# Windowed attention block: the remainder of the transposed probabilities through TensorE and ScalarE in every second step instead of every fourth

## The chip, the core and the metric

The kernel runs on one core of one Trainium2 chip. The metric is the device time of one execution in microseconds (us). A profiled execution gives, beside its own time, the start and length of the instructions of TensorE (PE, its weight loads PEld), VectorE (DVE), ScalarE (ACT), GpSimd (POOL) and the DMA queues.

## The reference, cut to what matters

```python
h = _layernorm(x, axis=-1) * (1 + ca) + sa                     # x: [2, 2048, 256]
x = x + ga * _L0_attn_ref(h, Wq, Wk, Wv, Wo)
h = _layernorm(x, axis=-1) * (1 + cb) + sb
x = x + gb * _L0_ffn_ref(h, ...)                               # shared expert + best of 8 experts
...
# attention: 16 heads of 16, window 128; a chunk of 128 queries sees its own and the previous 128 keys
scores = einsum('bhcid,bhcjd->bhcij', qc, k2) / sqrt(D)        # band mask: j in [i+1, i+128]
attn = softmax(where(valid, scores, -inf))
out = einsum('bhcij,bhcjd->bhcid', attn, v2)
```

## The kernel before, in words

The program has three stages: the projections (up to about 110 us), the attention (to about 436 us), and the experts (to the end). The change is in the attention.

**Tiling.** The 4096 tokens are 32 chunks of 128 tokens (two batches of 16 chunks). The 16 heads are four quads, so there are 128 quads; quad n belongs to chunk n // 4. `steps()` (L586) numbers the steps k, with k = 4c + p. Nothing plans the order: each engine's function (`pool` L689, `scalar` L761, `vector` L856, `tensor` L1114) is one list over k, and semaphores tie the lists together. An engine takes its list strictly in order. Below, "quad 3" means the quads with n % 4 = 3, "place 0" the steps with k % 4 = 0.

**The way of one quad.** TensorE makes the scores of own and previous keys (`scores`, L1133) in one of two PSUM areas. VectorE joins them where the band changes over (`join`, L862) and takes the negated row maximum (`row_max`, L867). ScalarE takes the exponentials (`exps`, L770, four instructions). TensorE transposes them into PSUM (`transpose_probs`, L1148). ScalarE copies the result to float16 (L800, the high part). The low part, that is the transposed value minus the high part, is made in one of two ways:

- by VectorE, `low` (L872): it reads PSUM and the high part and writes the difference to SBUF;
- by TensorE and ScalarE, where `rest_on_pe(n)` (L597) holds: `leave_rest` (L1151) transposes the same probabilities into the bank again, this time accumulating (four instructions, L1155), and adds minus the high part with one matmul of 512 columns (L1157), so that the remainder is left in PSUM; ScalarE copies it (L803).

`rests(n)` (L602) counts the quads up to n that go the second way; the waits that need "the low part of quad n" use it to choose the semaphore and the count.

GpSimd then makes from both parts those for the previous keys (`select_prev`, L701), and TensorE weighs the values with all four (`weigh`, L1179 to L1184, 24 small matmuls). VectorE sums parts out of PSUM and takes the inverse of the sums (`sum_parts`, L880 and L882), after quads 1 and 3 of a chunk; the next quad's `weigh` waits for that, since it writes the same bank. GpSimd divides (`divide`, L744), TensorE transposes the result (L1189, att), ScalarE copies it (L835), TensorE projects it (L1195), VectorE adds it to x (L887) and takes the statistics (L891, L896). GpSimd makes the inverse deviation (L711 to L724), ScalarE normalises (L807), GpSimd modulates (`modulate`, L733 and L735), TensorE transposes (L1189, h), ScalarE copies (L828). These come at most once or twice a chunk, each at a fixed place.

**The order around the change.** At step k TensorE takes: `transpose_probs(k)`, `leave_rest(k - 1)` where that quad goes that way, at place 3 the gate logits (L1195, wg_sb), `weigh(k - 2)`, at place 0 the projection, at place 2 the transposes of h, `scores(k + 3)`, at place 3 the transposes of att. ScalarE takes `exps(k + 1)`, the high part of quad k, then L803 of quad k - 1 where it applies, then at place 0 L807, at place 2 L828, at place 3 the logits (L832) and att (L835). VectorE takes `sum_parts` (places 0 and 2), `low(k - 1)` where it applies, `join(k + 2)`, `row_max(k + 2)`, and its once-a-chunk work. GpSimd takes `select_prev(k - 1)`, then at places 0 and 2 `divide`, at place 1 `modulate`, at place 2 the first and at place 3 the rest of the inverse deviation.

Three waits use the way that a quad goes: `select_prev(n)` waits for its low part; `transpose_probs(n)` waits for the low part of quad n - 2, whose bank it writes; `exps(n)` waits until quad n - 3's `leave_rest` has read the probabilities that it overwrites.

Chunks 3 to 6 have two instructions more (L824 on ScalarE, L903 on VectorE). The quads of chunks 0 and 16, the first of each batch, have two mask matmuls each (L1128, 512 columns). From step 120 to 131 ScalarE and VectorE also split the shared expert's weights (L813, L1066).

Of the kernel before, what the change touches and what calls it, by code (L numbers as in the profile page):

```python
# [51 lines left out]
QUADS = H // 4  # L52
# [491 lines left out]
def attend(nc, g, dram, t, p_sems):  # L544
# [52 lines left out]
    def rest_on_pe(n):  # L597


        return n % QUADS == 1  # L600

    def rests(n):  # L602


        return (n + QUADS - 1) // QUADS

    def turned():

# [80 lines left out]
    def pool(pool):  # L689
        OWN = 9  # L690

        def select_prev(n):

            slot = n % RING
            if rest_on_pe(n):
                pool.wait_ge(s["act_lo_done"], rests(n))
            else:
                pool.wait_ge(s["dve_lo_done"], n + 1 - rests(n))
            at_least(pool, s["pv_done"], n - 2)
            at_least(pool, s["prev_done"], n)  # L700
            nc.gpsimd.affine_select(  # L701
                out=pt_prev[:, slot].rearrange("p s h t -> p (s h) t"),
                in_=pt[:, slot].rearrange("p s h t -> p (s h) t"),
                compare_op=ALU.is_gt, fill=0.0, base=0, pattern=[[0, 8], [-1, P]],
                channel_multiplier=1).then_inc(s["prev_done"], 1)
# [55 lines left out]
    def scalar(act):  # L761
        def exps(n):

            slot = n % RING
            act.wait_ge(s["max_ready"], n + 1)
            at_least(act, s["p_transposed"], n - 2)
            at_least(act, s["rest_left"], rests(n - 3))
            own, _ = quad(n)
            for i in range(4):
                ins = nc.scalar.activation(probs[:, slot, i], own[:, i], ACT.Exp, bias=neg_max[:, slot, i:i + 1])  # L770
            ins.then_inc(s["exp_done"], 1)
# [20 lines left out]
        for k, c, p in steps():  # L792
# [8 lines left out]
            if live(k - 1) and rest_on_pe(k - 1):  # L801
                act.wait_ge(s["rest_left"], rests(k - 1))
                nc.scalar.activation(flat(pt[:, (k - 1) % RING, 1]), pt_ps[:, 1], ACT.Copy).then_inc(s["act_lo_done"], 1)  # L803
# [52 lines left out]
    def vector(dve):  # L856
# [189 lines left out]
        for k, c, p in steps():  # L1046
# [4 lines left out]
            if live(k - 1) and not rest_on_pe(k - 1):  # L1051
                low(k - 1)
# [759 lines left out]
```

## Time and profile before

| | |
|---|---|
| median of 3 runs | 1103.75 us (1101.56 to 1105.39) |
| the profiled execution: its time, its span | 1103.47 us, 1101.9 us |
| PE busy | 1028.4 us (93%) |
| PE weight loads busy | 956.4 us (87%) |
| DVE busy | 786.1 us (71%) |
| ACT busy | 599.2 us (54%) |
| POOL busy | 539.7 us (49%) |
| mean granted TensorE clock | 0.983 |

The span is from the first to the last instruction; the time has 1.6 us around it. A busy share over the whole span mixes the stages: VectorE's 71% is 97% inside the attention. A matmul's end is modelled by the profiler, and neighbours overlap, so for TensorE the distance from one start to the next says what an instruction takes of the engine. The same holds on the other engines, where an instruction's start often lies before its predecessor's end.

### The profile page before, as it was taken

What the parts mean: (1) busy time and instruction counts of PE and PEld (TensorE: products, weight loads), DVE (VectorE), ACT (ScalarE), POOL (GpSimd) and SP (SyncE); (2) the same over time, 40 slices, a digit from 0 to 9 for tenths busy, and PEclk for the clock granted to TensorE, in tenths of its full rate; (3) what the DMA queues carried; (4) which work ended last, traced back from release to release, by engine and by line L of the source; (5) the groups of instructions that cost most, each with busy time, mean ns of one, the idle gap of its engine ahead of it and who ended that gap; (6) DMA issues with size and microseconds to landing.
All of it is one profiled execution on the core that took longest, in us unless ns stands there. A gap on an engine that the chain in (4) does not pass through costs nothing.

```text
span 1101.9 us, 29880 instructions
## 1 busy us (share of the span) xinstructions
PE 1028.4 (93%) x10693; PEld 956.4 (87%) x10694; DVE 786.1 (71%) x1738; ACT 599.2 (54%) x1617; POOL 539.7 (49%) x1046
## 2 busy tenths in 40 slices
PE   4889798999999997888999999999999999999995
PEld 4887576777777776888999999999999999999995
DVE  5997899999899998456654544447577766757553
ACT  3665578888788887422533333335355554635332
POOL 5664278888788887500010000033556555456442
PEclk9999899999999998998999999999999999999998
DMA  5999745455775550040140001014143244141110
GB/s 163 312 312 299 230 124 149 139 162 162 224 198 158 159 153 26 25 153 21 40 144 30 29 30 40 30 40 154 50 152 130 82 160 162 48 162 40 54 44 29
DMA packets 137632, 132.59 MB, mean 120 GB/s; under 512 B 9904, under 2 KB 126640, under 8 KB 137520
## 3 DMA queue, kind: packets, MB, share of 16 engines
q1 hardware_dynamic: 125856, 92.84, 27.8%
q0 software_dynamic: 11664, 38.28, 9.8%
q8 instruction: 68, 1.11, 0.4%
q14 instruction: 44, 0.36, 0.1%
HBM read 89.66 MB, written 41.42 MB: 119 GB/s over the span
## 4 chain that ended last, share of the span: by engine, by line
PE 66%; POOL 11%; DVE 10%; issue 7%; ACT 5%; DMA 0%; POOLq 0%; DVEq 0%; ACTq 0%
PE s_ps L514 12%; PE s_ps L515 12%; PE s_ps L516 12%; POOL pt_prev L701 5%; PE pt_ps L1564 3%; PE pt_ps L1566 3%; PE pt_ps L1565 3%; PE pt_ps L1243 3%; PE pt_ps L1245 3%; PE pt_ps L1244 3%; DVE s_ps L862 3%; PE rows_ps L1195 2%; DVE neg_max L867 2%; ACT probs L770 2%; PE s_ps L1133 2%
## 5 line engine op out<-in xcount | busy, mean ns | idle before, releaser
L514 PE MATMUL s_ps<-s_h_hi,w_lo 128*128 128x256 f32 x1152 | 323.8, 281 | 1.5 <-issue 1.2
L515 PE MATMUL s_ps<-s_h_lo,w_hi 128*128 128x256 f32 x1152 | 322.1, 280 | 0.0
L516 PE MATMUL s_ps<-s_h_hi,w_hi 128*128 128x256 f32 x1152 | 321.5, 279 | 0.0
L514 PEld LDWEIGHTS s_ps<-s_h_hi,w_lo 128*128 128x128 f32 x1152 | 217.3, 189 | 2.1 <-issue 2.1
L515 PEld LDWEIGHTS s_ps<-s_h_lo,w_hi 128*128 128x128 f32 x1152 | 216.9, 188 | 0.1
L516 PEld LDWEIGHTS s_ps<-s_h_hi,w_hi 128*128 128x128 f32 x1152 | 216.6, 188 | 0.0
L143 POOL TENSOR_TENSOR scrap<-scrap 128x1 f32<-128x1 f32 x130 | 41.5, 326 | 310.0 <-DVE s_h_lo L909 159.5
L701 POOL TENSOR_SCALAR_AFFINE_SELECT pt_prev<-pt 128x1024 f16<-128x1024 f16 x128 | 142.3, 1112 | 53.4 <-DVE pt L872 26.7
L770 ACT ACTIVATE probs<-s_ps,neg_max 128x128 f32<-128x128 f32 x512 | 145.7, 371 | 18.7 <-DVE neg_max L867 17.4
L1474 ACT ACTIVATE gelu<-s_ps 128x256 f32<-128x256 f32 x160 | 61.0, 382 | 172.3 <-PE s_ps L516 170.7
L818 ACT ACTIVATE gelu<-s_ps 128x256 f32<-128x256 f32 x128 | 49.2, 384 | 186.1 <-PE s_ps L516 186.0
L921 DVE TENSOR_TENSOR a<-gelu,s_ps 128x256 f32<-128x256 f32 x128 | 53.9, 421 | 133.3 <-ACT gelu L818 132.1
L1503 DVE TENSOR_TENSOR a<-gelu,s_ps 128x256 f32<-128x256 f32 x160 | 66.9, 418 | 75.0 <-ACT gelu L1474 75.0
L1179 PE MATMUL o_ps<-v_win,pt 128*128 128x49 bf16 x512 | 82.9, 186 | 21.1 <-DVE inverse_sums L882 13.3
L862 DVE COPY_PREDICATED s_ps<-pick,s_ps 128x512 f32<-128x512 uint32 x128 | 87.6, 684 | 13.0 <-PE s_ps L1133 12.5
L867 DVE TENSOR_REDUCE neg_max<-s_ps 128x4 f32<-128x512 f32 x128 | 88.5, 691 | 4.4
L1564 PE MATMUL pt_ps<-w_hi,a_lo 128*128 128x256 f32 x320 | 91.2, 285 | 0.0
L1566 PE MATMUL pt_ps<-w_hi,a_hi 128*128 128x256 f32 x320 | 89.4, 279 | 0.0
L1565 PE MATMUL pt_ps<-w_lo,a_hi 128*128 128x256 f32 x320 | 89.4, 279 | 0.0
L1179 PEld LDWEIGHTS o_ps<-v_win,pt 128*128 128x128 f16 x512 | 52.1, 102 | 39.9 <-issue 22.3
L1148 PE MATMUL pt_ps<-ident,probs 128*128 128x128 f32 x512 | 84.4, 289 | 1.6 <-DVE pt L872 1.6
L1180 PE MATMUL o_ps<-v_win,pt 128*128 128x49 bf16 x512 | 82.4, 185 | 0.0
(245 smaller groups left out, 3189.9 us busy)
## 6 DMA issues: line engine op xcount, KB each, us to landing
w_raw_next<-in_W POOLq DMA_DIRECT2D x21, 1024.0 KB
qk_scratch<-qk_hilo SPq DMA_DIRECT2D x16, 1024.0 KB, 4.5
q_stack<-qk_scratch SPq DMA_DIRECT2D x128, 128.0 KB, 2.9
k_stack<-qk_scratch SPq DMA_DIRECT2D x128, 128.0 KB, 2.9
v_scratch<-v_rows SPq DMA_DIRECT2D x16, 400.0 KB, 2.8
v_win<-v_scratch SPq DMA_DIRECT2D x32, 200.0 KB, 3.3
x_res<-in_x SPq DMA_DIRECT2D x16, 256.0 KB, 3.0
h_rows_scratch<-h SPq DMA_DIRECT2D x32, 128.0 KB, 2.7
```

The lines of the kernel that those rows point to most:

```text
L514: nc.tensor.matmul(out, l_lo, r_hi, start=(i == 0), stop=False)
L515: nc.tensor.matmul(out, l_hi, r_lo, start=False, stop=False)
L516: last = nc.tensor.matmul(out, l_hi, r_hi, start=False, stop=(i == n - 1))
L701: nc.gpsimd.affine_select(out=pt_prev[:, slot].rearrange("p s h t -> p (s h) t"), in_=pt[:, slot].rearrange("p s h t -> p (s h) t"), compa ...
L770: ins = nc.scalar.activation(probs[:, slot, i], own[:, i], ACT.Exp, bias=neg_max[:, slot, i:i + 1])
L862: nc.vector.copy_predicated(own, pick, prev).then_inc(s["joined_ready"], 1)
L867: nc.vector.tensor_reduce(neg_max[:, n % RING, :], quad(n)[0], AX.X, ALU.max, negate=True).then_inc(s["max_ready"], 1)
L1148: ins = nc.tensor.transpose(pt_ps[:, n % 2, i * P:(i + 1) * P], probs[:, n % RING, i], g.ident[:])
L1179: nc.tensor.matmul(out, pt[:, slot, 1, i], own, start=True, stop=False)
L1564: nc.tensor.matmul(out, a_lo[:, k, cols], w_hi, start=(k == 0), stop=False)
L1565: nc.tensor.matmul(out, a_hi[:, k, cols], w_lo, start=False, stop=False)
L1566: ins = nc.tensor.matmul(out, a_hi[:, k, cols], w_hi, start=False, stop=(k == KF - 1))
```

## The change

Where the second way was taken by the quads with n % 4 = 1, it is now taken by all odd quads, that is by quads 1 and 3 of each chunk. The count follows.

```diff
     def rest_on_pe(n):
...
-        return n % QUADS == 1
+        return n % 2 == 1
...
     def rests(n):
...
-        return (n + QUADS - 1) // QUADS
+        return (n + 1) // 2
```

With the change, 32 quads more go through `leave_rest` and L803, and 32 instructions L872 are gone. `leave_rest` and L803 use bank 1 of `pt_ps`, which is the bank of every odd quad. The added instructions stand at place 0: `leave_rest(k - 1)` on TensorE between the transposes of quad 0 and `weigh` of quad 2, L803 on ScalarE between the high part of quad 0 and L807.

ScalarE over one chunk in the middle of the attention, from the high part of quad 0 to that of the next chunk (`L800`: high part, `L803`: remainder of a quad that goes through TensorE). Before:

```order
L800 ACTIVATE pt<-pt_ps 128x512
L807 ACTIVATE xn<-x_res,minus_mean,rstd 128x256
L770 ACTIVATE probs<-s_ps,neg_max 128x128 x4
L800 ACTIVATE pt<-pt_ps 128x512
L770 ACTIVATE probs<-s_ps,neg_max 128x128 x4
L800 ACTIVATE pt<-pt_ps 128x512
L803 ACTIVATE pt<-pt_ps 128x512
L828 ACTIVATE h_t<-rows_ps 128x256
L770 ACTIVATE probs<-s_ps,neg_max 128x128 x4
L800 ACTIVATE pt<-pt_ps 128x512
L832 ACTIVATE logits<-rows_ps 128x8
L835 ACTIVATE att_t<-rows_ps 128x256
```

With the change, from the end of the chunk before on:

```order
L835 ACTIVATE att_t<-rows_ps 128x256
L770 ACTIVATE probs<-s_ps,neg_max 128x128 x4
L800 ACTIVATE pt<-pt_ps 128x512
L803 ACTIVATE pt<-pt_ps 128x512
L807 ACTIVATE xn<-x_res,minus_mean,rstd 128x256
L770 ACTIVATE probs<-s_ps,neg_max 128x128 x4
L800 ACTIVATE pt<-pt_ps 128x512
L770 ACTIVATE probs<-s_ps,neg_max 128x128 x4
L800 ACTIVATE pt<-pt_ps 128x512
L803 ACTIVATE pt<-pt_ps 128x512
L828 ACTIVATE h_t<-rows_ps 128x256
```

A second L803 stands now between the high part of quad 0 and L807; nothing else moved.

TensorE at place 0 of the same chunk, with the transposes of att just ahead of it. Before:

```order
L1133 MATMUL s_ps<-k_stack,q_stack 128x256 x4
L1189 MATMUL rows_ps<-ident,att 128x128 x2
L1148 MATMUL pt_ps<-ident,probs 128x128 x4
L1179 MATMUL o_ps<-v_win,pt 128x49
L1180 MATMUL o_ps<-v_win,pt 128x49
```

With the change:

```order
L1133 MATMUL s_ps<-k_stack,q_stack 128x256 x4
L1189 MATMUL rows_ps<-ident,att 128x128 x2
L1148 MATMUL pt_ps<-ident,probs 128x128 x4
L1155 MATMUL pt_ps<-ident,probs 128x128 x4
L1157 MATMUL pt_ps<-pt,minus_ident 128x512
L1179 MATMUL o_ps<-v_win,pt 128x49
L1180 MATMUL o_ps<-v_win,pt 128x49
```

The four transposes and the matmul of quad 3 stand now between the transposes of quad 0 and the weighing of quad 2.

## Rows read from the trace of the kernel before

**Rows 1.** Busy time by stretch, chunks 7 to 13: engines, clock, DMA share, GB/s

```profile
200.00:262.00 62.00, 59.91 (x942) 48.36 (x940) 59.97 (x124) 52.22 (x163) 55.05 (x115) 1.00 0.59 164
```

**Rows 2.** L1157 in three stretches of 20 us: durations in ns, first and last start

```profile
L1157 PE MATMUL pt_ps<-pt,minus_ident x2: 379/379/379, 255.4 to 265.0; 128*128 128x512 f16 x2
...
L1157 PE MATMUL pt_ps<-pt,minus_ident x2: 379/379/379, 176.6 to 187.2; 128*128 128x512 f16 x2
...
L1157 PE MATMUL pt_ps<-pt,minus_ident x2: 379/379/379, 275.6 to 287.4; 128*128 128x512 f16 x2
```

**Rows 3.** Timeline of POOL: start, us, line, operation, idle before and its releaser

```profile
249.49 1.20 POOL L701 TENSOR_SCALAR_AFFINE_SELECT pt_prev<-pt 128x1024 f16<-128x1024 f16 x1
...
252.14 1.09 POOL L701 TENSOR_SCALAR_AFFINE_SELECT pt_prev<-pt 128x1024 f16<-128x1024 f16 x1
...
255.43 0.72 POOL L735 TENSOR_TENSOR h<-xn,shift_b 128x256 f32<-128x256 f32 x1
256.60 1.09 POOL L701 TENSOR_SCALAR_AFFINE_SELECT pt_prev<-pt 128x1024 f16<-128x1024 f16 x1 [0.45 <-ACT pt L803]
...
259.07 1.20 POOL L701 TENSOR_SCALAR_AFFINE_SELECT pt_prev<-pt 128x1024 f16<-128x1024 f16 x1
...
261.72 1.09 POOL L701 TENSOR_SCALAR_AFFINE_SELECT pt_prev<-pt 128x1024 f16<-128x1024 f16 x1
```

**Rows 4.** Timeline of PE, the same chunk

```profile
250.74 0.20 PE L1179 MATMUL o_ps<-v_win,pt 128*128 128x49 bf16 x1 [0.20 <-POOL pt_prev L701]
...
252.40 0.51 PE L1133 MATMUL s_ps<-k_stack,q_stack 64*128 64x256 f32 x4
...
254.95 0.60 PE L1155 MATMUL pt_ps<-ident,probs 128*128 128x128 f32 x4
255.39 0.38 PE L1157 MATMUL pt_ps<-pt,minus_ident 128*128 128x512 f16 x1
...
255.89 0.18 PE L1179 MATMUL o_ps<-v_win,pt 128*128 128x49 bf16 x1
...
256.49 0.42 PE L1189 MATMUL rows_ps<-ident,h 128*128 128x128 f32 x2
...
259.26 0.44 PE L1189 MATMUL rows_ps<-ident,att 128*128 128x128 f32 x2
259.54 0.60 PE L1148 MATMUL pt_ps<-ident,probs 128*128 128x128 f32 x4
260.33 0.20 PE L1179 MATMUL o_ps<-v_win,pt 128*128 128x49 bf16 x1 [0.19 <-POOL pt_prev L701]
```

**Rows 5.** Timeline of DVE, the same chunk

```profile
250.24 0.64 DVE L872 TENSOR_TENSOR pt<-pt_ps,pt 128x512 f16<-128x512 f32 x1
250.79 0.68 DVE L862 COPY_PREDICATED s_ps<-pick,s_ps 128x512 f32<-128x512 uint32 x1
...
252.95 0.69 DVE L862 COPY_PREDICATED s_ps<-pick,s_ps 128x512 f32<-128x512 uint32 x1 [0.15 <-PE s_ps L1133]
253.68 0.69 DVE L867 TENSOR_REDUCE neg_max<-s_ps 128x4 f32<-128x512 f32 x1
...
255.54 0.20 DVE L882 RECIPROCAL inverse_sums<-o_ps 128x8 f32<-128x8 f32 x1
```

**Rows 6.** Timeline of ACT, the same chunk

```profile
254.41 1.14 ACT L770 ACTIVATE probs<-s_ps,neg_max 128x128 f32<-128x128 f32 x4
255.43 0.62 ACT L800 ACTIVATE pt<-pt_ps 128x512 f16<-128x512 f32 x1
255.90 0.62 ACT L803 ACTIVATE pt<-pt_ps 128x512 f16<-128x512 f32 x1
...
261.02 0.62 ACT L800 ACTIVATE pt<-pt_ps 128x512 f16<-128x512 f32 x1
```

**Rows 7.** Timeline of PE, in chunk 16

```profile
275.58 0.38 PE L1157 MATMUL pt_ps<-pt,minus_ident 128*128 128x512 f16 x1
275.80 0.19 PE L1179 MATMUL o_ps<-v_win,pt 128*128 128x49 bf16 x1
```

**Rows 8.** Waits of PE, 160 to 200 us (chunks 3 to 6): us in total, times, longest

```profile
PE o_ps L1179 <- DVE inverse_sums L882: 5.4, 8, 1.2
```

## The prediction

> **What bounds the kernel now.** I read the busy times by stretch first, then the distances between the matmuls L1157 (one a chunk), then the chain of waits, and last the timelines of the four engines over one chunk.
>
> From 200 to 262 us the busy times say little by themselves: PE 59.91 of 62 us (97%), VectorE 59.97 (97%), GpSimd 55.05 (89%), ScalarE 52.22 (84%) [rows 1]. Each of the first two could be the bound. The attention repeats with great regularity: L1157 comes every 9.58 us (255.4 to 265.0 us) in 20 of the chunks, every 10.6 us in chunks 3 to 6, and 10.6 and 11.8 us after the last at chunk 16 and 17 [rows 2]. The question is what closes in 9.58 us.
>
> The chain of waits closes so: the selection of quad 2 starts on GpSimd at 249.49 us [rows 3]; it releases `weigh` at 250.74, after which TensorE projects and starts the scores of quad 3 at 252.40 [rows 4]; these release the join at 252.95 and, behind it, the maximum at 253.68 [rows 5]; the exponentials start at 254.41, the high part of quad 2 at 255.43, the remainder of quad 1 (L803) at 255.90 [rows 6]; this releases the selection of quad 1 at 256.60, and GpSimd comes without idle time to the selection of quad 2 at 259.07 [rows 3]. That is 9.58 us after the start. I call it the **old circle**. It goes over all four engines, and none of them is full: GpSimd idles 0.45 us a chunk ahead of the selection of quad 1 [rows 3]; VectorE waits 0.15 us for the scores [rows 5]; TensorE waits 0.30 us ahead of the `weigh` at 260.33 (0.79 us after L1148's start, where such transposes take 0.49) [rows 4].
>
> **What leaves VectorE.** One L872 a chunk. It takes 0.55 us of the queue (250.24 to the next start at 250.79 [rows 5]). It is not in the old circle, and VectorE's next instruction in the circle, the join of quad 3, already waits for TensorE. So in the 20 regular chunks it is worth nothing: cover is TensorE's scores. In chunks 3 to 6 it is different. There TensorE idles 5.4 us for VectorE's inverse sums [rows 8], VectorE is full, and a chunk takes 10.6 us [rows 2]; the gain is 0.55 us each, to 10.05, since the other circles (below) stay under that: 4 x 0.55 = **2.2 us gained**.
>
> **What TensorE gets.** From the start of L1155 (254.95) over L1157 (255.39) to the next `weigh` (255.89) are 0.94 us [rows 4]. But that `weigh` also needs the inverse sums, whose instruction ends at 255.54 + 0.20 = 255.74 us [rows 5], just ahead of it. Where that is not late, in chunk 16, the `weigh` starts 0.22 us after L1157 (275.58 to 275.80 [rows 7]) in place of 0.50. So `leave_rest` takes 0.44 + 0.22 = 0.66 us; 0.94 is the upper bound. I take 0.66, since the row of chunk 16 is the only one with the wait away. The Trainium skill, "TensorE: Matmul & The Clock Gate", section "Back-to-back issue gap", has a matmul of N columns followed after N / 2.4 + 2.5 ns, an estimated 216 ns at 512 columns. Rows 7 agree with it, the ordinary rows (0.50) do not; by the page the time is the forecast below, by the ordinary rows that of the first rival.
>
> TensorE's own round is then 9.58 - 0.30 - 0.28 = 9.00 us without waits, and 9.00 + 0.66 = **9.66 us** with the change. At the place in question, `weigh` of quad 2 could start at 259.54 + 0.49 + 0.66 = 260.69 in place of 260.33 us: 0.36 us late by the old clock. That reaches the old circle, but as the circle over TensorE it closes: `weigh` of quad 1, scores, att, quad 0, `leave_rest` (0.69 + 0.44 + 0.28 + 0.49 + 0.66, the first three from the same timeline), `weigh` of quad 2 to the next scores 1.66, from there to L803 3.50, to the selection 0.70, and 1.14 to `weigh` of quad 1: 9.56 us, below the rest.
>
> **What ScalarE gets, and the new circle.** One L803 more at place 0. It takes 0.47 us of the queue and releases GpSimd 0.70 us after its start (255.43, 255.90, 256.60 [rows 6, 3]). Queued behind it is only L807, which has idle time ahead of it. But the selection of quad 3, which waited for VectorE (L872, done by 250.88) and so started when GpSimd was free, at 252.14 and 261.72 [rows 3], now waits for it. By the old clock the high part of quad 0 starts at 261.02 [rows 6], L803 at 261.49, the selection at 262.19: **0.47 us late**. Who waits for that selection: GpSimd goes on to `divide`, the selection of quad 0 and `modulate`, all without idle time, until 255.43 + 0.72 = 256.15 us [rows 3]; with 0.05 us for the semaphore TensorE could transpose h at 256.20, and does so at 256.49 [rows 4]. So there is 0.28 us of slack. From there TensorE runs without a wait to the transposes of att at 259.26 [rows 4], and 1.76 us later comes the high part of quad 0 at 261.02 [rows 6]. This closes a circle that was not there before: 252.14 to 262.19, less the slack: 10.05 - 0.28 = **9.77 us**. It is the longest of all; the chunk goes from 9.58 to 9.77, 0.19 us more.
>
> **The sum.** Regular chunks: 20 x 0.19 = +3.8 us. Chunks 16 and 17: the masks fill TensorE there, so it pays up to the whole 0.66 us in each; I take 0.3 for the first and 0.66 for the second, +0.9. Chunks 3 to 6: -2.2. At the start (chunks 0 to 2) and in the last two chunks, VectorE has extra work and is near full; each L872 less may give up to 0.55 us, each `leave_rest` may cost 0.66; bounds -2 and +2, I take 0. The experts are untouched. Sum: +2.5 us on the profiled execution's 1103.5 (0.3 below the median of the runs shown): **1106.0 us**.
>
> **The rivals.** 0.3% (3.3 us) is about what a measurement of this kernel tells from no change; the forecast lies just inside it.
>
> *TensorE pays 0.94 us.* If the 0.50 us behind L1157 belong to it and not to the inverse sums, TensorE's round is 9.58 - 0.30 + 0.94 = 10.22 us. Then 20 x 0.64 = 12.8, the masks 1.6, chunks 3 to 6 give 4 x (10.6 - 10.22) = 1.5 back: +12.9, **1116 us**. For it: all regular chunks show 0.94. Against: rows 7, and the inverse sums that end 0.15 us before. Chance 0.13.
>
> *VectorE was the bound (the other side).* VectorE is 97% busy [rows 1]; if the gap of 0.45 us before the selection of quad 1 goes back to its queue, a shorter queue closes it, and GpSimd's full round of 9.58 - 0.45 = 9.13 us is next: 20 x -0.45 = -9.0, chunks 3 to 6 another -2.2: **1092 us**. It decides at the join of quad 3: it must wait for VectorE's queue, not for the scores. Against it stands the wait of 0.15 us there [rows 5]. The Trainium skill, "Perfetto Trace Analysis", section "Identifying the Most-Contended Engine", judges TensorE by the busy share of its weight loads, here 48.36 of 62 us or 78% [rows 1], and the other engines by theirs. By that rule VectorE is the most contended engine, and this time is the rule's. Chance 0.08.
>
> *The copy is hidden after all.* If the slack ahead of h is 0.47 us or more (a semaphore or a copy that is shorter here than in my rows), the old circle stays: 1103.5 - 2.2 + 0.9, **1102 us**, and down to 1100 with gains at both ends. It also covers that the change does little because the circles shift about. Chance 0.19, a sixth of it below 0.3%.
>
> *The forecast* has 0.60; its own range is 1103 to 1110, since a semaphore more or less in the new circle moves 20 chunks by 0.05 to 0.1 us each, and half of it lies above the 0.3%.
>
> **How the numbers follow.** Faster: 0.08 + 0.03 = 0.11. Slower: 0.13 + 0.30 = 0.43. Same: 0.46. The range from 1100 to 1114 us takes in the hidden copy and the forecast with their unknown ends, and leaves out VectorE's rival and most of TensorE's.
>
> **What the profile after should show.** L1157 twice a chunk, L1157 and L803 64 times each, L872 64 times in place of 96. In the regular chunks a period near 9.77 us. GpSimd idle ahead of two selections a chunk, both released by L803: some 0.3 us ahead of quad 3. VectorE's busy share in the stretch down to about 90% with longer waits for the scores; TensorE waits for little. Chunks 3 to 6 at about 10.05 us. A period of 10.2 with TensorE never waiting would show the first rival, one below 9.5 the second, 9.58 the third. The forecast is wrong if the `weigh` behind the added L1157 starts more than 0.3 us after it with its inputs ready, or if the selection of quad 3 isn't released by L803.

## The result and the profile after

| | before | after |
|---|---|---|
| median | 1103.95 us (1101.56 to 1105.39, 4 runs) | 1113.66 us (1111.66 to 1114.54, 4 runs) |
| the profiled execution's span | 1101.9 us | 1112.9 us |
| PE busy | 1028.4 us | 1049.7 us |
| DVE busy | 786.1 us | 769.9 us |
| ACT busy | 599.2 us | 612.7 us |

The ratio is 1.0075, with a 95% interval of 1.0054 to 1.0097: slower by 6 to 11 us, where 2.5 us were forecast. The busy time by stretch, one engine after the other with its instructions, then clock, DMA share and GB/s, over the stretch of [rows 1]:

```profile
200.00:262.00 62.00, 61.88 (x942) 50.22 (x941) 55.46 (x115) 53.46 (x165) 53.05 (x106) 1.00 0.56 156
```

TensorE has gone from 59.91 to 61.88 of 62 us, VectorE from 59.97 to 55.46 (89%). The start of one instruction a chunk, `v_minus` (L1038 on VectorE), gives the chunk's period. All periods below are distances between its starts. Chunk by chunk:

| chunks | before | after | difference |
|---|---|---|---|
| 0 to 2 (118.12 to 149.28; 120.88 to 151.71) | 31.16 | 30.83 | -0.33 |
| 3 to 6, each | 10.53, 10.65, 10.65, 10.66 | 10.51, 10.60, 10.61, 10.60 | -0.17 in all |
| 20 regular, each | 9.58 | 9.86 | +5.8 in all |
| the two with masks | 11.06, 11.36 | 11.42, 12.02 | +1.02 |
| 7 and the last | 9.71, 12.97 | 9.65, 13.08 | +0.05 |

That is 6.4 us. The distance from the first start to the last has grown by 7.9; the other 1.5 us is one stall of TensorE in a single chunk (chunk 18), for which the profile shows no releaser:

```profile
308.12 0.18 PE L1184 MATMUL o_ps<-v_minus,pt_prev 128*128 128x48 bf16 x1
309.63 0.20 PE L1179 MATMUL o_ps<-v_win,pt 128*128 128x49 bf16 x1 [1.33 <-issue]
```

The span's growth of 11.0 us also has 2.8 us from an attention that began later, at 120.88 instead of 118.12 us, ahead of any instruction that changed. Some 2 us of that arise between 105 and 117 us, where TensorE's granted clock fell. The stretch from 112 to 116 us, after the change and then before it (the third number from the end is the clock, as a share of full speed):

```profile
112.00:116.00 4.00, 4.00 (x8) 1.90 (x8) 2.20 (x4) 1.14 (x4) 0.00 (x0) 0.58 1.07 378
```

```profile
112.00:116.00 4.00, 4.00 (x12) 1.61 (x10) 1.14 (x2) 2.19 (x9) 0.00 (x0) 1.00 1.04 337
```

A mean of 0.58 is the lower of the two levels (1.2 and not 2.4 GHz) for most of the 4 us; in the 4 us ahead TensorE had been busy for 3.00, against 3.45 before. In the kernel before the clock fell later, to 0.74 from 120 to 124 us.

The late start and the stall do not look like plain scatter. Over the twelve profiles of this study the start lies at 118.3 to 121.2 us (mean 120.2) in the seven kernels with the change or half of it, and at 117.5 to 118.7 (mean 118.0) in the five without. A stall of 0.40 to 1.33 us marked "issue" stands in chunk 18 in five of those seven, and in none of the five. Why they go with the change was not tested. What the change does to the circles of a chunk is the 6.4 us by periods, which lie inside the interval of the ratio.

**The circle that sets 9.86 us.** The timeline of TensorE over one chunk (start, duration, engine, line; the small matmuls of each `weigh` but its first left out):

```profile
243.42 0.44 PE L1189 MATMUL rows_ps<-ident,att 128*128 128x128 f32 x2
243.70 0.60 PE L1148 MATMUL pt_ps<-ident,probs 128*128 128x128 f32 x4
244.13 0.60 PE L1155 MATMUL pt_ps<-ident,probs 128*128 128x128 f32 x4
244.57 0.38 PE L1157 MATMUL pt_ps<-pt,minus_ident 128*128 128x512 f16 x1
244.79 0.19 PE L1179 MATMUL o_ps<-v_win,pt 128*128 128x49 bf16 x1
...
246.43 0.51 PE L1133 MATMUL s_ps<-k_stack,q_stack 64*128 64x256 f32 x4
...
249.57 0.38 PE L1157 MATMUL pt_ps<-pt,minus_ident 128*128 128x512 f16 x1
249.91 0.18 PE L1179 MATMUL o_ps<-v_win,pt 128*128 128x49 bf16 x1
...
250.51 0.42 PE L1189 MATMUL rows_ps<-ident,h 128*128 128x128 f32 x2
...
253.28 0.44 PE L1189 MATMUL rows_ps<-ident,att 128*128 128x128 f32 x2
253.56 0.60 PE L1148 MATMUL pt_ps<-ident,probs 128*128 128x128 f32 x4
```

And VectorE between the scores of quad 3 (246.43) and the `weigh` of quad 0 (249.91):

```profile
246.98 0.69 DVE L862 COPY_PREDICATED s_ps<-pick,s_ps 128x512 f32<-128x512 uint32 x1 [0.46 <-PE s_ps L1133]
247.71 0.69 DVE L867 TENSOR_REDUCE neg_max<-s_ps 128x4 f32<-128x512 f32 x1
248.32 0.41 DVE L887 TENSOR_TENSOR x_res<-rows_ps,x_res 128x256 f32<-128x256 f32 x1
248.77 0.43 DVE L891 BATCH_NORM_STATS2 stats<-x_res 128x6 f32<-128x256 f32 x1
249.11 0.54 DVE L880 TENSOR_REDUCE att_raw<-o_ps 128x128 f32<-128x384 f32 x1
249.57 0.20 DVE L882 RECIPROCAL inverse_sums<-o_ps 128x8 f32<-128x8 f32 x1
```

The scores of quad 3 release the join, which VectorE had waited 0.46 us for. Its list then runs without a gap to the inverse sums, which release `weigh` of quad 0 at 249.91, 3.48 us after the scores. From there TensorE's own list runs to the next scores of quad 3: 3.37 us to the transposes of att (253.28), 0.28 to those of quad 0, 1.09 over them and the added `leave_rest` to `weigh` of quad 2 (243.70 to 244.79), and 1.64 to the scores (244.79 to 246.43). 3.48 + 3.37 + 0.28 + 1.09 + 1.64 = **9.86 us**. I call it the **circle over the sums**. Of it the kernel before had 3.49 (252.40 to 255.89), 3.37 and 0.28 by the same ends [rows 4], 0.49 for the transposes without the wait behind them, and 1.65 (260.33 to the next scores at 261.98): 9.28 us, 0.30 below the period, hidden by the old circle.

The circle that was forecast exists too, but second. GpSimd and ScalarE in the same chunk:

```profile
245.65 0.63 ACT L803 ACTIVATE pt<-pt_ps 128x512 f16<-128x512 f32 x1
```

```profile
246.36 1.09 POOL L701 TENSOR_SCALAR_AFFINE_SELECT pt_prev<-pt 128x1024 f16<-128x1024 f16 x1 [0.42 <-ACT pt L803]
...
249.64 0.73 POOL L735 TENSOR_TENSOR h<-xn,shift_b 128x256 f32<-128x256 f32 x1
250.66 1.09 POOL L701 TENSOR_SCALAR_AFFINE_SELECT pt_prev<-pt 128x1024 f16<-128x1024 f16 x1 [0.29 <-ACT pt L803]
```

The selection of quad 3 waits for the added L803, as forecast. But `modulate` ends at 249.64 + 0.73 = 250.37, and TensorE transposes h only at 250.51: 0.14 us later. The semaphore takes 0.05 of it, as the sums first will show (256.36 to 256.41), so 0.09 us are slack. This circle would close at 9.77 us.

### The profile page after: what moved, and what is told of

Its sections match the earlier page's. It is cut to its first block, busy times and chain, and to the rows that moved or that the text cites. A ratio compares the mean times of both kernels' runs of the same rounds, so it can differ in the third digit from the quotient of the medians.

```text
span 1112.9 us, 30200 instructions
## 1 busy us (share of the span) xinstructions
PE 1049.7 (94%) x10853; PEld 974.0 (88%) x10854; DVE 769.9 (69%) x1706; ACT 612.7 (55%) x1649; POOL 539.5 (48%) x1046
## 4 chain that ended last, share of the span: by engine, by line
PE 52%; DVE 1%; issue 0%; POOL 0%; ACT 0%; POOLq 0%; DVEq 0%; ACTq 0%
PE s_ps L514 11%; PE s_ps L515 11%; PE s_ps L516 11%; PE pt_ps L1564 3%; PE pt_ps L1566 3%; PE pt_ps L1565 3%; PE pt_ps L1243 2%; PE pt_ps L1244 2%; PE pt_ps L1245 2%; PE o_ps L1542 1%; POOL out_dram L1406 0%; DVE high_is L1007 0%; DVE chunk_at L1013 0%; DVE gated_y L928 0%; PE rows_ps L1266 0%
## 5 line engine op out<-in xcount | busy, mean ns | idle before, releaser
L143 POOL TENSOR_TENSOR scrap<-scrap 128x1 f32<-128x1 f32 x130 | 38.3, 301 | 311.4 <-DVE s_h_lo L909 159.3
L701 POOL TENSOR_SCALAR_AFFINE_SELECT pt_prev<-pt 128x1024 f16<-128x1024 f16 x128 | 141.7, 1107 | 62.5 <-ACT pt L803 41.1
L800 ACT ACTIVATE pt<-pt_ps 128x512 f16<-128x512 f32 x128 | 80.1, 626 | 6.7 <-PE pt_ps L1148 6.7
```

The lines of the kernel that those rows point to most:

```text
L701: nc.gpsimd.affine_select(out=pt_prev[:, slot].rearrange("p s h t -> p (s h) t"), in_=pt[:, slot].rearrange("p s h t -> p (s h) t"), compa ...
```

## The experiments

Every kernel was timed in alternation with the kernel before on its chip: the first four against 1103.78 us (21 runs), the next four against 1104.22 (25 runs), the last two against 1104.16 (23 runs). The expectations of the first four rest on the account above, the later ones also on what had been measured by then.

### TensorE's part alone

Four more transposes and a matmul of 512 columns at place 0, into bank 0, ahead of the transposes of quad 0, which then overwrite it; VectorE still makes quad 3's low part.

```diff
+            if n > 0 and n % QUADS == 0:
+                pe.wait_ge(s["hi_done"], n)
...
+            if n > 0 and n % QUADS == 0:
+                for i in range(4):
+                    nc.tensor.transpose(pt_ps[:, n % 2, i * P:(i + 1) * P], probs[:, n % RING, i], g.ident[:])
+                nc.tensor.matmul(pt_ps[:, n % 2], g.minus[:], flat(pt[:, (n - 1) % RING, 0]), start=True, stop=True)
             for i in range(4):
                 ins = nc.tensor.transpose(...)
```

> The kernel before, with TensorE's part of the change alone: ahead of the transposes of every quad 0 (from chunk 1 on) TensorE makes the same four transposes and one matmul of 512 columns more, into the same bank; ScalarE, VectorE and GpSimd do what they did. The output is unchanged. Theory (the circle from the scores of quad 3 over VectorE's join, maximum, addition to x, statistics, sums and inverse to the weighing of quad 0, and from there along TensorE's list to the next scores of quad 3; 9.28 us before, 9.86 us in the changed kernel): the period of the regular chunks goes from 9.58 to 9.85-9.95 us, and the time to 1109-1112 us. Rival A (ScalarE's copy and GpSimd's wait for it make the loss, the circle of the prediction): the period stays at 9.58, the time at 1103-1105. Rival B (TensorE is simply full, 9.00 + 0.66 us): 9.6 to 9.7, the time 1104-1107.

Measured: 1112.17 us (6 runs), ratio 1.0067 [1.0045 to 1.009]; period 9.86 us, chunks 3 to 6 10.65. Neither TensorE nor VectorE has a new wait beyond that of the join for the scores of quad 3 (0.44 us). TensorE's time alone gives the period of the whole change. And with VectorE's L872 kept, nothing is lost: its removal was worth nothing in the regular chunks and 0.05 us in each of chunks 3 to 6.

### ScalarE's part alone

ScalarE copies 128x512 a second time at place 0, into a tensor that nobody reads; the selection of quad 3 waits for that copy, and so do TensorE's next transposes into the bank (left out below).

```diff
+            if live(k - 1) and p == 0:
+                act.wait_ge(s["dve_lo_done"], k - rests(k - 1))
+                nc.scalar.activation(flat(extra), pt_ps[:, 1], ACT.Copy).then_inc(s["extra_done"], 1)
...
+            if n % QUADS == 3:
+                pool.wait_ge(s["extra_done"], n // QUADS + 1)
```

> The kernel before, with ScalarE's part of the change alone: at place 0 ScalarE copies the bank of quad 3 once more into a tensor that nobody reads, after VectorE has made the low part as before, and the selection of quad 3 and the next transposes into that bank wait for the copy. The output is unchanged. Theory (each circle counts by itself, the longest decides): TensorE's circle stays at 9.28, but the circle of the prediction is closed with 9.77, so the period goes to 9.75-9.80 us and the time to 1107-1109 us. Rival (only TensorE's part costs anything): 9.58 and 1103-1105.

Measured: 1112.53 us (6 runs), ratio 1.0067 [1.0042 to 1.0093]; period 9.85 us. It was to be 9.75 to 9.80, and the time 1107 to 1109. ScalarE, GpSimd and TensorE in one chunk (lines stand 3 to 8 lower here):

```profile
255.77 0.63 ACT L809 ACTIVATE extra<-pt_ps 128x512 f16<-128x512 f32 x1
...
256.53 1.09 POOL L704 TENSOR_SCALAR_AFFINE_SELECT pt_prev<-pt 128x1024 f16<-128x1024 f16 x1 [0.40 <-ACT extra L809]
...
259.81 0.73 POOL L738 TENSOR_TENSOR h<-xn,shift_b 128x256 f32<-128x256 f32 x1
...
260.60 0.44 PE L1197 MATMUL rows_ps<-ident,h 128*128 128x128 f32 x2
```

TensorE transposes h 0.06 us after `modulate` ends (259.81 + 0.73 = 260.54): no slack, so the forecast circle binds here. It is 0.08 us longer than in my sum, 0.06 of it because the copy releases GpSimd 0.76 us after its start (255.77 to 256.53) and not 0.70. So **either** engine's added work alone costs its share, 0.28 us a chunk for TensorE's and 0.27 for ScalarE's; together they cost 0.28 and not the sum, since they lie in two circles side by side.

### The sums first, in the changed kernel

The addition to x and the statistics go behind the sums on VectorE. That takes about 0.8 us (L887, L891) out of the 3.48 of the circle over the sums, and leaves the forecast circle alone.

```diff
             if p in (0, 2) and inside(c, 1):
                 sum_parts(c - 1, p // 2)
+            if p == 2 and inside(c, 2):
+                add_to_x(c)
+                statistics(c)
...
-            if p == 1 and inside(c, 2):
-                add_to_x(c)
-                statistics(c)
```

> The changed kernel, but VectorE adds to x and takes the statistics behind the sums and the inverse (at place 2) in place of ahead of them (at place 1); the amount of work is the same. Theory: 0.79 us leave the circle that binds, it falls to 9.07, and the next longest decides, the prediction's with 9.76-9.77: the period goes from 9.86 to 9.76 us, and the time from 1113.7 to 1108-1112. Rival B (TensorE is full, whatever VectorE's order is): 9.86 and 1113-1114. If the circle of the prediction is not real: 9.6 to 9.7 us.

Measured: 1108.41 us (10 runs), ratio 1.0036 [1.0022 to 1.005]; period 9.80 us, 0.04 more than expected. The rows of the forecast circle:

```profile
255.63 0.73 POOL L735 TENSOR_TENSOR h<-xn,shift_b 128x256 f32<-128x256 f32 x1
...
256.41 0.44 PE L1189 MATMUL rows_ps<-ident,h 128*128 128x128 f32 x2
```

255.63 + 0.73 = 256.36, and TensorE follows 0.05 us later: the slack is gone and the forecast circle sets the time. (TensorE is busy for all of the 62 us here too; that it is not TensorE's own list that sets 9.80 is shown by the run with both moves, below.)

### The copy first, in the changed kernel

ScalarE copies quad 3's remainder before the high part of quad 0, which takes 0.47 us out of the forecast circle alone.

```diff
+        def rest_copy(n):
...
+                if p == 0:
+                    rest_copy(k - 1)
                 act.wait_ge(s["p_transposed"], k + 1)
...
-            if live(k - 1) and rest_on_pe(k - 1):
-                act.wait_ge(s["rest_left"], rests(k - 1))
-                ...
+            if p != 0 or not live(k):
+                rest_copy(k - 1)
```

> The changed kernel, but at place 0 ScalarE copies the remainder of quad 3 before the high part of quad 0, so that GpSimd gets it up to 0.47 us earlier. Theory: the circle over ScalarE and GpSimd gets shorter (from 9.77 to about 9.3), but it does not bind, so the period stays at 9.86 us and the time at 1113-1115 (the high part of quad 0 comes later, but the circle doesn't hold it). Rival A (that circle binds in truth, with 0.1 us that the rows don't show): the period falls to 9.6-9.8 and the time to 1108-1112.

Measured: 1110.58 us (8 runs), ratio 1.0065 [1.0046 to 1.0084]; period 9.86 us. The time came out 2.4 us below the range expected, the period as expected. With the forecast circle shortened alone, the period does not move, and with the other shortened (the sums first) it falls. The two together name the circle over the sums as the bound.

### Both moves, in the changed kernel

The sums first and the copy first together, with the two edits above.

> The changed kernel with both moves of the two runs before: VectorE sums first at place 2, and ScalarE copies the remainder of quad 3 first at place 0. Theory: the circle over VectorE (9.86) goes by the first move, the one over ScalarE and GpSimd (9.80 as measured with the first move alone) loses 0.47 by the second, and what is left is TensorE's own round, 9.86 less its two waits of 0.15 and 0.12 us: the period goes to 9.57-9.65 us, the time to 1104-1108. If the 9.80 of the first move alone was TensorE being full: 9.80.

Measured: 1102.3 us (10 runs), ratio 0.9981 [0.9967 to 0.9996]; period 9.58 us. The time came out lower than expected, the period as expected. With both circles shortened TensorE is busy for 62.00 of 62 us and waits for nothing: its own round is left, 9.58 us. Without the added 0.66 it is 8.92 us, worked out and not measured by itself. The period of the kernel before is thus reached again by two moves of order.

### h later in chunks 3 to 6

To win the 0.55 us forecast there: in the changed kernel L903, which waits for h in VectorE's list, goes one place later, behind `v_minus`.

```diff
-            if p == 2 and inside(c, 3) and c - 3 < 2 * SUB:
+            if p == 3 and inside(c, 3) and c - 3 < 2 * SUB:
                 rest_of_h(c)
```

> The changed kernel, but in chunks 3 to 6 VectorE makes the remainder of h (L903) at the end of its work of place 3 in place of the end of place 2, so that it no longer waits 0.49 us for ScalarE's copy ahead of the low part of quad 2. Theory (in these chunks the circle is VectorE's work of places 1 to 3, with L903 and its wait, and TensorE's weighing of quad 2, projection and scores at place 0, in which the low part of quad 3 doesn't lie): the period of chunks 3 to 6 goes from 10.60 to 10.0-10.2 us, the regular chunks stay at 9.86, the time falls by about 2 us to 1110-1113. Rival (something else holds these chunks): 10.6.

Measured: 1110.77 us (6 runs), ratio 1.0053 [1.0032 to 1.0073]; chunks 3 to 6 10.51 us instead of 10.0 to 10.2 (the four distances that hold an L903, now one distance later). A miss. The wait ahead of L903 is gone and `v_minus` takes 0.36 us instead of 0.73, but L903 itself has grown, from 0.43 us in the changed kernel (first fence, VectorE's timeline) to 1.31 in this one (second), behind a selection that GpSimd began 0.16 us earlier (last fence):

```profile
181.15 0.43 DVE L903 TENSOR_TENSOR s_h_lo<-h_t,s_h_hi 128x256 fp32r<-128x256 f32 x1 [0.49 <-ACT h_t L828]
```

VectorE's timeline in this kernel:

```profile
170.51 0.36 DVE L1038 TENSOR_SCALAR v_minus<-v_win 128x800 bf16<-128x800 bf16 x1
170.78 1.31 DVE L903 TENSOR_TENSOR s_h_lo<-h_t,s_h_hi 128x256 fp32r<-128x256 f32 x1
172.02 0.54 DVE L880 TENSOR_REDUCE att_raw<-o_ps 128x128 f32<-128x384 f32 x1
```

GpSimd's at the same time:

```profile
170.62 1.20 POOL L701 TENSOR_SCALAR_AFFINE_SELECT pt_prev<-pt 128x1024 f16<-128x1024 f16 x1
```

### The selection first, in the kernel before

The first part of the inverse deviation on GpSimd goes behind the selection of quad 2, so that this selection starts about 1 us earlier: the old circle is broken without touching VectorE's or TensorE's work.

```diff
-            if p == 2 and inside(c, 2):
-                rstd_first(c)
             if p == 3 and inside(c, 2):
+                rstd_first(c)
                 rstd_rest(c)
```

> The kernel before, but GpSimd takes the first part of the inverse deviation (L711 to L713, 1.05 us) behind the selection of quad 2 (at place 3) in place of ahead of it (at place 2). Theory: the old circle of 9.58 us loses 1.05, and the next longest are VectorE's own round, 9.31, and the circle over TensorE and VectorE, 9.28: the period goes to 9.3-9.4 us and the time to 1098-1101. Rival (GpSimd or TensorE being 89 to 97% busy is the bound): 9.5 to 9.58, no change.

Measured: 1100.06 us (10 runs), ratio 0.9963 [0.9949 to 0.9976]; period 9.44 us, chunks 3 to 6 10.28. The busy time from 200 to 262 us:

```profile
200.00:262.00 62.00, 61.20 (x947) 48.77 (x946) 60.86 (x126) 53.37 (x167) 55.90 (x115) 1.00 0.58 162
```

VectorE is busy 60.86 of 62 us and has no row among the waits: here, and with the three moves below, its list is the bound. So the old circle did set 9.58, and VectorE's list stood 0.14 us below it. The 9.44 is above the 9.3 to 9.4 expected: VectorE's list had been taken as 9.31 us.

### Three moves in the kernel before

The selection first, the sums first, and h later.

> The kernel before with three moves and no change in the amount of work: GpSimd's selection of quad 2 first, VectorE's sums first at place 2, and the remainder of h later in chunks 3 to 6. Theory: VectorE's own round of 9.31 us bounds the regular chunks (9.31-9.4), and 10.1-10.2 in place of 10.65 in chunks 3 to 6: 20 x -0.25 - 4 x 0.5 = -7 us, to 1095-1099. Rival: no more than the selection alone.

Measured: **1096.57 us** (6 runs), ratio 0.993 [0.9908 to 0.9953]; period 9.44 us, chunks 3 to 6 9.7 (9.68 to 9.71). It beats both kernels, and chunks 3 to 6 fell further than the 10.1 to 10.2 expected. Here the later L903 does pay: the selection is earlier as well and ends before it (167.41 + 1.09 = 168.50 against 168.65), and L903 (L902 in this kernel) takes 0.41 us, not 1.31:

```profile
168.65 0.41 DVE L902 TENSOR_TENSOR s_h_lo<-h_t,s_h_hi 128x256 fp32r<-128x256 f32 x1
```

GpSimd's timeline there:

```profile
167.41 1.09 POOL L701 TENSOR_SCALAR_AFFINE_SELECT pt_prev<-pt 128x1024 f16<-128x1024 f16 x1
168.47 0.30 POOL L711 TENSOR_TENSOR newv<-mean_var,eps 128x1 f32<-128x1 f32 x1
```

### The change with four moves, and half the change with four moves

The four moves are those three and the copy first. One kernel has the change; in the other, quad 3 goes through TensorE in every second chunk only:

```diff
-        return n % QUADS == 1
+        return n % QUADS == 1 or n % (2 * QUADS) == 3
```

> The change with four moves of order: the first part of the inverse deviation behind the selection of quad 2, the sums ahead of the addition to x, h of chunks 3 to 6 one place later, ScalarE's copy of quad 3's remainder ahead of the high part of quad 0. My account: every circle is then under TensorE's own round with the added leave_rest, which was 9.58 us with two of these moves; so the period is 9.55 to 9.6 us, chunks 3 to 6 at 9.7 to 9.9, the time 1098 to 1101 us, and the change costs about 0.14 us a chunk against the kernel before with three moves (9.44), because the work it takes from VectorE it gives to an engine that has as little room. Rival: with VectorE relieved as well, the four engines' lists fit better and the period falls to 9.44 or less: 1094 to 1096 us; then the change would be worth having once the order is mended.

> The kernel before with the same four moves, and quad 3 of every second chunk alone through TensorE and ScalarE. VectorE's own round was 9.44 us with three moves; half a low part less makes it 9.17 on average; TensorE's own round is then 8.92 + 0.33 = 9.25 on average. My account: chunks of two kinds, 9.3 to 9.5 us each, mean 9.35 to 9.45, the time 1092 to 1096 us. Rival (the slower kind of chunk sets the pace, since nothing is buffered over a chunk): mean above 9.5, 1098 us or more.

Measured: 1101.89 us (12 runs), ratio 0.998 [0.9964 to 0.9997], period 9.59; and 1099.92 us (12 runs), ratio 0.9966 [0.9951 to 0.9981], periods of 9.41 and 9.79 in turn, mean 9.60. With the change, the row of the stretch is:

```profile
200.00:262.00 62.00, 62.00 (x958) 52.56 (x955) 56.29 (x116) 55.61 (x169) 54.91 (x114) 1.00 0.59 164
```

TensorE is busy for all of the stretch. The full change came out 0.9 us above its range in time and inside it in period. The half change is a miss: 9.35 to 9.45 us and 1092 to 1096 were expected. By the periods (9.59 and 9.60 against 9.44) both are slower than the kernel with three moves and no change; by the ratios the full change is clearly so, the intervals of the half change and of the three moves still meet. The VectorE time that is freed (0.55 us a chunk) can bring at most 9.44 down, and TensorE's own round is by then 9.58. In the half version nothing of the quick chunk is carried over to the slow one, as its rival had it; why the slow chunk takes 9.79 and not 9.59 was not settled.

## Why the prediction was right in its sign and low in its size

Its range (1100 to 1114 us) holds the 1113.66, by 0.3 us, and that is in part luck: the range given for the forecast itself ended at 1110, and the circle that sets the time was taken as harmless. It had slower at 0.43 and the same at 0.46, and forecast 1106.0.

- **What VectorE gives.** Right in the regular chunks: worth nothing (TensorE's part alone has L872 and the same 9.86). The second rival, VectorE as the bound, is excluded. By the Trainium skill, "Perfetto Trace Analysis", section "Identifying the Most-Contended Engine", VectorE at 97% against TensorE's weight loads at 78% [rows 1] was the engine to relieve. The runs disagree: 0.55 us less on VectorE gave nothing (9.86 with and without L872), 0.66 us more on TensorE cost 0.28. VectorE's list became the bound only after the old circle was broken (9.44).
- **What `leave_rest` costs.** Right: 0.44 + 0.22 = 0.66 us (244.13, 244.57, 244.79), so the first rival falls with its 0.94. The Trainium skill, "TensorE: Matmul & The Clock Gate", section "Back-to-back issue gap", gives for a single matmul N / 2.4 + 2.5 ns, an estimated 216 ns for 512 columns; the row's 0.22 us agrees.
- **The step that failed** is "TensorE's own round is then 9.58 - 0.30 - 0.28", with the circles over TensorE closing "below the rest". The 0.28 us ahead of `weigh` of quad 0 were taken off as a wait for the inverse sums. But these sums come 3.49 us after TensorE's own scores of quad 3 [rows 4, 5], and still 3.48 us after them with the change: the wait belongs to a circle and does not shrink when TensorE gets more to do elsewhere in it. The rows were there: 3.49 + 3.37 + 0.28 + 0.49 + 0.66 + 1.65 = 9.94 us, and measured were 9.86, 0.06 of the difference because transposes followed by more transposes take 0.43 and not 0.49. So a regular chunk pays 0.28 us and not 0.19: 5.8 instead of 3.8 us.
- **The new circle.** It is real and its mechanism as described: ScalarE's part alone has 9.85, the sums first 9.80. In the changed kernel it is second, at 9.77, and so no change to it alone shows (the copy first). The copy's release was put at 0.70 us; it is 0.70 to 0.71 in the changed kernel and 0.75 to 0.76 in ScalarE's part alone.
- **Chunks 3 to 6.** The step "VectorE is full" failed: -0.2 us instead of -2.2. VectorE's list there waits 0.49 us for h ahead of L903. The L872 that went stands between the inverse sums that release `weigh` of quad 2 and the join of quad 3, beside TensorE's weighing, projection and scores. In the kernel before that join came hardly later than its scores allowed, 0.61 us after their start (TensorE's row, then VectorE's):

```profile
184.21 0.51 PE L1133 MATMUL s_ps<-k_stack,q_stack 64*128 64x256 f32 x4
```

```profile
184.82 0.69 DVE L862 COPY_PREDICATED s_ps<-pick,s_ps 128x512 f32<-128x512 uint32 x1
```

A join that the scores release comes 0.55 to 0.56 us after their start (246.43 to 246.98), so some 0.05 us could be won, as measured. The rest became a wait for those scores; in the changed kernel:

```profile
176.48 0.70 DVE L862 COPY_PREDICATED s_ps<-pick,s_ps 128x512 f32<-128x512 uint32 x1 [0.43 <-PE s_ps L1133]
```

- **Masks** +1.0 for +0.9; **the start** (chunks 0 to 2) -0.3 for 0.
- **The sum.** With the sizes measured it is +6.4 us instead of +2.5. The medians lie 9.7 apart, by an interval of 6.0 to 10.7 us. The copy first, whose periods are those of the changed kernel, came to ratio 1.0065. The later start and the stall of chunk 18, which go with the change in these profiles, may be part of the rest between 6.4 and 9.7; no run tested it, and it stays open.

Of the profile after, the forecast signs held for the count of L1157 and L803, VectorE's share (89%), and the two waits of GpSimd for L803 a chunk (0.42 us ahead of quad 3 instead of 0.3). The period and chunks 3 to 6 did not. Neither of the two signs by which the forecast was to be wrong appeared: the `weigh` follows the added L1157 by 0.22 us, and the selection of quad 3 is released by L803. They tested the circle that was written down, and the one that binds was another.

## What to carry to other kernels

Before a wait is taken out of an engine's round, ask who ends it, and whether that one was started by the same engine one round earlier: if so, the wait is part of a circle, and work added to the engine anywhere else in that circle costs in full. Write down every circle that passes the changed place with its length, not only the one that binds: here four lay within 0.7 us (9.58 the old circle, 9.44 VectorE's list, 9.28 over the sums, 8.92 TensorE's own round by the sum above), and the change lifted the third above the first. Where lists are this close, the order is worth more than the balance: three moved calls gave 0.7%, and moving work between engines on top took 0.15 us a chunk of it back. Where a call is moved in VectorE's list, look too at what GpSimd has begun at that time.

## What was not expected of the hardware

- The same instruction's length on VectorE depends on what GpSimd began before it. L903 (128x256, both inputs in SBUF) took 0.43 us where it began at 181.15, just ahead of GpSimd's L744 (181.18), which then took 0.66 us instead of its 0.40. After its move it began at 170.78, behind a selection (170.62), and took 1.31 us: until 172.09, 0.30 us past that selection's end (170.62 + 1.17 to the next start on GpSimd, 171.79). L1038 (128x800, bf16) is alike: 0.36 us where it began ahead of a selection (243.13 and 243.26), 0.73 where it began behind one, in chunks 3 to 6 of the changed kernel. GpSimd's timeline there,

```profile
182.85 1.09 POOL L701 TENSOR_SCALAR_AFFINE_SELECT pt_prev<-pt 128x1024 f16<-128x1024 f16 x1
183.91 0.30 POOL L719 TENSOR_TENSOR newt<-rstd 128x1 f32<-128x1 f32 x1
```

and VectorE's at the same time:

```profile
183.43 0.73 DVE L1038 TENSOR_SCALAR v_minus<-v_win 128x800 bf16<-128x800 bf16 x1
```

  It ended at 184.16, 0.25 us behind the selection's end at 183.91. L872, with one input in PSUM, kept its 0.63 to 0.69 us in these kernels. The Trainium skill, "SBUF — State Buffer", section "Who interferes with whom", has it that VectorE and GpSimd share a pair of ports as an exclusive lock, for a VectorE operation in a two-port mode, or with two SBUF inputs against a GpSimd instruction that reads SBUF, and that who issues first holds the pair for the whole instruction. The order of the starts in these rows agrees, and in the kernel with three moves the same instruction, begun behind the selection's end, is short again; no run was made to measure it by itself.
- ScalarE's copy of 128x512 releases GpSimd 0.66 to 0.76 us after its start, though the rows of the copy itself differ by 0.04 us only (0.60 to 0.64).
- TensorE has a single stall marked "issue" in some profiles, always in chunk 18 and only in kernels with the change (1.5 us by the period here; 10.66 instead of 9.80 us with the sums first, 11.31 instead of 9.86 with h later, 10.15 with both moves and with four), and none in others (the kernel before, TensorE's part alone, the copy first). What makes it is not shown.
